# Two-layer graph network: y copied earlier in the turn, slot matrix made a turn ahead, part of the set-up reordered

### What does this kernel compute?

```python
h = relu(layernorm(x))
x = x + segment_sum over edges of (h[src] @ weight[type16]), by dst
h = relu(layernorm(x))
rel_weights = einsum('rb,bio->rio', coeff, basis)
agg = segment_sum(h[src], dst * 32 + type32)
x = x + einsum('nri,rio->no', agg, rel_weights) / max(in_degree, 1) + h @ self_weight + bias
```

### Which lines change?

VectorE copies y of group A right behind send 3, ahead of send 4; group A's slot matrix of the next turn is made at the end of a turn. In layer 0 the two subtractions that split h move from VectorE to GpSimd, and accT is zeroed behind the first gathers. The senders' list and its offsets lie in another tile (`scratch`), so that the first transfer and the first offsets of a layer can be made before the turn table is there; the first one-hot keys of layer 0 are built ahead of the turn table, and TensorE turns the two rows for that table before it turns the keys.

```diff
-        srcB = flat[:, 0:SE]
+        srcB = scratch[:, 0:SE].bitcast(i32)
-        offset = flat[:, at:at + SE // 2].bitcast(bf16)
+        offset = scratch[:, SE:SE + SE // 2].bitcast(bf16)
...
                     sp.wait_ge(s_store_sorted, 32)
-                    sp.wait_ge(s_codeT, 1)
-                    sp.wait_ge(s_srows, 1)
+                    sp.wait_ge(s_w1ps, 1)
                 else:
                     sp.wait_ge(s_offset[0], total + 1)
                     sp.sem_inc(s_fetch, 1)
-                total = load_total(sp, l)
-                sp_turn.first()
+                    sp.wait_ge(s_selfps, 1)
...
                 broadcast_senders(0, 0)
+                if l == 0:
+                    sp.wait_ge(s_srows, 1)
+                total = load_total(sp, l)
+                sp_turn.first()
...
-            nc.gpsimd.memset(accT[:, :], 0.0).then_inc(s_zeroed[0], 1)
+            def remainder(c):
+                pool.wait_ge(s_hi[0], c + 1)
+                nc.gpsimd.tensor_tensor(chunk(h, c), chunk(h, c), chunk(h3, c)[:, :, 0, 0:D], ALU.subtract)\
+                    .then_inc(s_rest[0], 1)
+
+            def lowest(c):
+                pool.wait_ge(s_mid[0], c + 1)
+                nc.gpsimd.tensor_tensor(chunk(h3, c)[:, :, 2, 0:D], chunk(h, c), chunk(h3, c)[:, :, 1, 0:D],
+                                        ALU.subtract).then_inc(s_lo[0], 1)
+
+            for c in range(NCH):
+                remainder(c)
+                if c > 0:
+                    lowest(c - 1)
+            lowest(NCH - 1)
...
                     gather_group(b, GT)
+
+                if l == 0:
+                    nc.gpsimd.memset(accT[:, :], 0.0).then_inc(s_zeroed[0], 1)
...
+                def sender_offsets(n):
+                    act.wait_ge(s_srcB[l], n * 16 + 16)
+                    nc.scalar.activation(offset, srcB, ACT.Identity, bias=first[:, :]).then_inc(s_offset[l], 1)
+
+                sender_offsets(0)
                 if l == 0:
                     act.wait_ge(s_codeps, 1)
...
-                sender_offsets(0)
                 total = load_total(act, l)
...
             pe.wait_ge(s_code, 1)
+            for a in range(2):
+                last = nc.tensor.matmul(ps_srows[:, a * P:a * P + SP2], sbase[0:SP2, a:a + 1], ident[0:SP2, 0:SP2],
+                                        start=True, stop=True)
+            last.then_inc(s_srowps, 1)
             for j in range(ST):
...
-                    if c > 1:
+                    if l == 1 and c > 1:
                         remainder(l, c - 2)
-                    if c > 2:
+                    if l == 1 and c > 2:
                         lowest(l, c - 3)
...
             dve.sem_inc(s_code, 1)
+            def first_hots(l):
...
+                for b in range(2):
+                    group_keys(l, b, b, 0)
+                dve.wait_ge(s_keyw[l], 2)
+                for b in range(2):
+                    for k in range(HOTS):
+                        build_hots(l, b, k)
+
+            first_hots(0)
             dve.wait_ge(s_srowps, 1)
...
+                first_slots(0, 0, 0, 0)
                 with dve.Fori(0, total) as q:
...
                     next_send(3)
+                    take_y(q, 0)
                     next_send(4)
-                    first_slots(q, 0, i, w)
+                    next_key(3)
                     dve.wait_ge(s_hot[l], q * (2 * HOTS) + HOTS)
-                    group_keys(0, ni * 2, nw)
+                    group_keys(l, 0, ni * 2, nw)
                     dve.wait_ge(s_keyw[l], q * 2 + 3)
                     next_hots(0, 0)
-                    take_y(q, 0)
-                    next_key(3)
                     add_group(q, 0, *spans[0])
...
                     take_y(q, 1)
                     add_group(q, 1, *spans[1])
                     add_block(q, w, base)
+                    first_slots(q + 1, 0, ni, nw)
                     dve_turn.go()
```

More of the change, by code:

```diff
@@ L192, in two_layer_gnn_kernel @@
         at += 3 * D
-        offset = flat[:, at:at + SE // 2].bitcast(bf16)
-        assert at + SE // 2 <= 5 * SE
+        offset = scratch[:, SE:SE + SE // 2].bitcast(bf16)
+        assert at <= 5 * SE
         nat = [onehot[0:G, 0, :], aggs[0:G, :], onehot[0:G, 1, :],
@@ L709, in _ @@
                     act.wait_ge(s_srows, 1)
-                def sender_offsets(n):
-                    act.wait_ge(s_srcB[l], n * 16 + 16)
-                    nc.scalar.activation(offset, srcB, ACT.Identity, bias=first[:, :]).then_inc(s_offset[l], 1)
-                sender_offsets(0)
                 total = load_total(act, l)
@@ L815, in _ @@
             last.then_inc(s_codeps, 1)
[L816 to L819, removed]
             pe.wait_ge(s_codeT, 1)
@@ L1024, in remainder @@
                 dve.wait_ge(s_hi[l], c + 1)
-                if l == 1:
-                    dve.wait_ge(s_hTps, c + 1)
+                dve.wait_ge(s_hTps, c + 1)
                 nc.vector.tensor_tensor(chunk(h, c), chunk(h, c), chunk(h3, c)[:, :, 0, 0:D], ALU.subtract)\
@@ L1047, in layernorm @@
                     variance(l, c)
-                    if c > 1:
+                    if l == 1 and c > 1:
                         remainder(l, c - 2)
-                    if c > 2:
+                    if l == 1 and c > 2:
                         lowest(l, c - 3)
                 scale(l, NCH - 1)
[L1053 to L1057, removed]
+                if l == 1:
+                    remainder(l, NCH - 2)
+                    lowest(l, NCH - 3)
+                    remainder(l, NCH - 1)
+                    lowest(l, NCH - 2)
+                    lowest(l, NCH - 1)
             layernorm(0)
@@ L1182, in _, with group_keys, build_hots @@
             dve.sem_inc(s_code, 1)
+            def group_keys(l, b, g, w):
+                nc.vector.scalar_tensor_tensor(
+                    keyw[:, b, :, :],
+                    wtab[:, bass.ds(w, 1)].rearrange("p (a e) -> p a e", a=1).broadcast_to([P, GT, 8]),
+                    float(-KEYS[l]),
+                    keyT[l][:, bass.ds(g, 1), :].rearrange("p a (c e) -> p (a c) e", e=1).broadcast_to([P, GT, 8]),
+                    ALU.mult, ALU.add).then_inc(s_keyw[l], 1)
+            def build_hots(l, b, k):
+                cs = slice(k * HOTT, (k + 1) * HOTT)
+                nc.vector.tensor_tensor(
+                    hot_v[l][b][:, cs, :].rearrange("p c (k e) -> p c k e", e=8),
+                    iotaK[l][:, :, :, :].rearrange("p h r n -> p (h r n)")
+                    .rearrange("p (a k e) -> p a k e", a=1, e=8).broadcast_to([P, HOTT, KEYS[l] // 8, 8]),
+                    keyw[:, b, cs, :].rearrange("p c (a e) -> p c a e", a=1)
+                    .broadcast_to([P, HOTT, KEYS[l] // 8, 8]), ALU.is_equal).then_inc(s_hot[l], 1)
+            def first_hots(l):
+                dve.wait_ge(s_const, 7)
+                dve.wait_ge(s_rows, 3)
+                dve.wait_ge(s_keyT, 2)
+                dve.wait_ge(s_keypad, 3)
+                dve.wait_ge(s_srcT, 1)
+                for b in range(2):
[5 more added lines that the diff above has]
+            first_hots(0)
             dve.wait_ge(s_srowps, 1)
@@ L1216, in _ @@
                     layernorm(1)
+                if l == 1:
+                    dve.wait_ge(s_slothot[0], dve_spans.value() + total * 2 + 2)
                 nc.vector.memset(slotv[:, :], 0.0).then_inc(s_spanstep[l], 1)
@@ L1231, in _ @@
                 dve_spans.zero()
[L1233 to L1257, removed]
+                if l == 1:
+                    first_hots(1)
                 if l == 1:
@@ L1390, in next_hots @@
                         dve.wait_ge(s_tiles[l], q * (2 * UNITS) + (b * UNITS + unit_of[(k + 1) * HOTT - 1] + 1))
-                        build_hots(b, k)
+                        build_hots(l, b, k)
                     next_send(3)
+                    take_y(q, 0)
                     next_send(4)
-                    first_slots(q, 0, i, w)
+                    next_key(3)
                     dve.wait_ge(s_hot[l], q * (2 * HOTS) + HOTS)
-                    group_keys(0, ni * 2, nw)
+                    group_keys(l, 0, ni * 2, nw)
                     dve.wait_ge(s_keyw[l], q * 2 + 3)
                     next_hots(0, 0)
-                    take_y(q, 0)
-                    next_key(3)
                     add_group(q, 0, *spans[0])
@@ L1425, in _ @@
                     dve.wait_ge(s_hot[l], q * (2 * HOTS) + 2 * HOTS)
-                    group_keys(1, ni * 2 + 1, nw)
+                    group_keys(l, 1, ni * 2 + 1, nw)
                     dve.wait_ge(s_keyw[l], q * 2 + 4)
```

### What does the profiler show before the change?

One profiled execution on the slowest core, in us unless ns is written; L12 is line 12 of the kernel. 1 busy time (PEld: TensorE's weight loads), 2 busy tenths in 40 slices (PEclk: granted clock), 3 DMA queues, 4 the chain that ended last, 5 costly groups with the idle time before them and its releaser, 6 DMA issues.

```text
span 3152.5 us, 110890 instructions
## 1 busy us (share of the span) xinstructions
PE 2749.9 (87%) x38795; PEld 2315.1 (73%) x38796; DVE 2027.1 (64%) x5792; ACT 838.2 (27%) x2138; POOL 2285.5 (72%) x2300
## 2 busy tenths in 40 slices
PE   3099989889988888888868999999999999999998
PEld 3077777777777777777757888888888888888887
DVE  8866665666666666665676666666666666666666
ACT  2022222222222222222232222222222222222222
POOL 5067777777777777777747777777777777777774
PEclk9998998998999999999979999999999999999999
DMA  4022222222222222222212222222222222222222
GB/s 126 9 62 59 60 59 59 60 59 59 60 59 59 59 59 64 61 59 56 58 62 53 58 58 58 59 59 59 59 58 58 59 59 59 59 58 58 59 59 59
DMA packets 94254, 187.17 MB, mean 59 GB/s; under 512 B 40720, under 2 KB 40726, under 8 KB 94080
## 3 DMA queue, kind: packets, MB, share of 16 engines
q0 software_dynamic: 71680, 113.68, 18.2%
q1 hardware_dynamic: 22555, 73.25, 6.9%
HBM read 179.65 MB, written 7.13 MB: 59 GB/s over the span
## 4 chain that ended last, share of the span: by engine, by line
PE 61%; DVE 10%; issue 10%; DVEq 9%; POOL 5%; DMA 4%; ACT 1%; ACTq 0%; SPq 0%; POOLq 0%
PE ps L908 22%; PE ps L924 17%; PE ps L888 8%; PE ps L876 5%; POOL gath L570 5%; PE ps L938 4%; DVEq L379 4%; DMA gath<-table,idx 3%; DVE swork L1273 3%; PE ps L898 2%; PE ps L929 1%; DVE swork L1137 1%; DVE swork L1138 1%; DVEq L361 1%; DVEq L1343 1%
## 5 line engine op out<-in xcount | busy, mean ns | idle before, releaser
L570 POOL DMA_INDIRECT gath<-table,idx x2240 | 2251.9, 1005 | 817.3 <-issue 655.8
L1273 DVE TENSOR_TENSOR swork<-swork,iotaT 128x768 bf16<-128x768 bf16 (+2 forms) x1804 | 819.1, 503 | 452.3 <-PE ps L908 228.4
L908 PE MATMUL ps<-h,swork 128*128 128x192 bf16 x9408 | 966.2, 254 | 1.5 <-DVE swork L1273 1.5
L908 PEld LDWEIGHTS ps<-h,swork 128*128 128x128 bf16 x9408 | 782.9, 100 | 97.0 <-issue 75.3
L924 PE MATMUL ps<-skeyhot,swork 128*64 128x288 bf16 x8064 | 659.2, 292 | 12.2 <-issue 12.2
L736 ACT ACTIVATE swork<-ps 128x192 bf16<-128x192 f32 x896 | 295.8, 330 | 1336.5 <-PE ps L908 1327.8
L876 PE MATMUL ps<-onehot,gath 128*64 128x112 bf16 (+1 forms) x10080 | 403.1, 216 | 161.8 <-DMA gath<-table,idx 112.4
L888 PE MATMUL ps<-W,aggs 65*70 65x65 f32 (+1 forms) x7168 | 512.5, 232 | 3.2
L876 PEld LDWEIGHTS ps<-onehot,gath 128*64 128x64 bf16 (+1 forms) x10080 | 359.8, 112 | 206.9 <-issue 181.4
L1286 DVE TENSOR_SCALAR skeyhot<-siotaK,skeys 128x576 bf16<-128x576 int16 (+1 forms) x902 | 421.3, 472 | 137.2 <-PE ps L924 131.5
L924 PEld LDWEIGHTS ps<-skeyhot,swork 128*64 128x64 bf16 x8064 | 390.9, 109 | 153.0 <-issue 123.1
(11 more groups left out here) (180 smaller groups left out, 917.4 us busy)
## 6 DMA issues: line engine op xcount, KB each, us to landing
swork<-sorted_src SPq DMA_DIRECT2D x114, 512.0 KB
gath<-table,idx POOLq DMA_INDIRECT x2240, 2.5
table<-h SPq DMA_DIRECT2D x10, 495.0 KB, 3.9
out_x<-h SPq DMA_DIRECT2D x5, 280.0 KB
xs<-in_x SPq DMA_DIRECT2D x1, 960.0 KB
onehot<-in_src SPq DMA_DIRECT2D x2, 275.0 KB
aggs<-in_dst SPq DMA_DIRECT2D x2, 275.0 KB
onehot<-in_edge_type SPq DMA_DIRECT2D x2, 275.0 KB
```

The source lines that it names most:

```text
L570: nc.gpsimd.indirect_dma_start(out=gath[:, b, c, 0:3 * DP], out_offset=None, in_=table[l], in_offset=bass.IndirectOffsetOnAxis(ap=idx[:, b ...
L908: last = nc.tensor.matmul(ps_pick[j % 2], sends[:, j % DEEP, t - c0, :], h3[:, t, :, 0:D], start=(t == c0), stop=(t == c1 - 1))
L1273: piece = nc.vector.tensor_tensor(sends[:, j % DEEP, t0 - c0:t1 - c0, :].rearrange("p t (k e) -> p t k e", e=8), offset[:, j * P:(j + 1) * ...
```

### How fast was the old version?

| | |
|---|---|
| median of 3 runs | 3165.22 us (3153.38 to 3169.33) |
| profiled execution | 3154.24 us, its span 3152.5 us |
| PE busy | 2749.9 us, 87% |
| POOL busy | 2285.5 us, 72% |
| DVE busy | 2027.1 us, 64% |
| ACT busy | 838.2 us, 27% |
| layer 0, 300 to 1580 us: PE waits for gathered rows | 94.8 us, 41 times |
| layer 0, 300 to 1580 us: PE waits for the copy of y | 11.4 us, 11 times |
| first pick of layer 0 starts at | 161.46 us |
| last scale of layer 0's layer norm ends; first edge work of DVE starts | 32.5 us; 36.28 us |

### What did the forecast say?

The prediction took GpSimd's gathers to bind, or nearly, in both layers. From 3,165 us it took 17 us for the second layer's turns and 11 us for the start: 3,137 us, 3,112 to 3,158 in 8 of 10 cases.

### Faster or slower?

The kernel now needs 0.87% more time.

The changed kernel took 3185.2 us (median of 7 runs, 3182.9 to 3192.7), the kernel before 3156.62 us (7 runs, 3148.69 to 3169.33): 1.0087 times before, with a 95% interval of 1.0065 to 1.0108. It is slower by 0.9%; 3,137 us were forecast.

A forecast was written before the change was run, and what follows sets the result against it.

The forecast's parts named there:

- Gathers bind, so the y copy buys little: Both layers: GpSimd's gathers bind or nearly; hiding TensorE's 55.0 us y wait gains 0.3 us a turn, 17 us over 56 turns.
- The gathers keep their length: Both layers: the sum of 3,137 us counted no change in the gathers' length, whose mean was 0.990 and 1.011 us.
- the sentence on the slower side: Both loops: VectorE's denser order after y slows 2,240 gathers by 0.02 us each, 45 us, giving 3,199 us; slower had 0.05.
- The start gains 11 us: Start's serial chain: h's splits leaving VectorE save 6 us, the senders' transfer and offsets going ahead of the turn table 4.9.

### Why was the prediction wrong?

**The main cause.** The change is 0.9% slower because GpSimd's gathers, which follow each other without a pause beyond 0.3 us, set the length of nearly every turn in both layers, and the new order of VectorE's work makes them longer on average. The 2,240 gathers took 2251.9 us before and 2292.6 us after, 40.7 us more, against 29.3 us more in the whole span, 5.3 us gained at the start included. (A second profile of the kernel before has 2266.9 us; it differs in the first layer, so what stands clear of such spread is the second layer, where the gathers took 81.8 and 83.1 us beyond 0.942 us each in the two profiles of before, and 109.2 after.) The part of the change that does it is the slot matrix made a turn ahead together with key 3 in front of the first one-hot keys: with these two put back and all the rest of the change kept, the gathers took 2232.4 us and the kernel 3128.7 us, 0.993 times before (0.9903 to 0.9957) where the change has 1.0087. That the gathers bind was tried by making nine a group instead of ten, with that part of the messages left out: the changed kernel fell from 3185.2 to 2925.23 us, and was then faster by 188 us than the kernel before with nine, 3113.59. TensorE's clock is no rival: in the second loop the granted clock fell from 1.00 of full speed (2.4 GHz) to 0.98, with stretches at 1.2 GHz, but each of the nine falls from 1820 to 2620 us came 1.5 to 4 us behind a wait of some 2.5 us for gathered rows, so it followed from the gathers.

**Gathers bind, so the y copy buys little.** The gathers do bind, but the size came out right by luck. The forecast was that TensorE's 55 us of waiting for y would vanish, and that 17 us of it would reach the end, because GpSimd waited up to 0.3 us a turn for TensorE and could give that up. The wait for y vanished. But GpSimd had no such slack: the 48 pauses put down to TensorE are 0.30 us each, like the 925 others, and all pauses together (282.2 + 14.6 us) with 983.39 us of gathers fill 1280.2 of 1,280 us. With the early copy of y as the only change the kernel took 3145.0 us, 0.9927 times before, and a turn of the second layer fell from 26.3 to 25.95 us, 0.4 us where 0.3 was forecast. All of that came from shorter gathers: 20 of them took 1.0 us beyond 0.942 us each, 1.4 before.

**The gathers keep their length.** This is the step that failed. The sum held the gathers at their old length and put a longer one into the sentence on the slower side alone, as VectorE's denser order after y: 0.02 us on each of 2,240 gathers, 45 us. They got 1023 - 1005 = 18 ns longer on average, 40.7 us in all, so that sentence named the outcome and nearly its size (3,199 us; measured 3185.2), while the forecast gave slower 5%. The rise of the mean between the layers, 0.990 to 1.011 us, already showed that the length is not fixed.

**What stretches a gather.** With no VectorE work beside it a gather took 0.94 us in both kernels. With four more bf16 comparisons of two inputs on VectorE a turn, gathers that began beside these took 1.165 us; with four more f32 sums of one input, 0.946 us. The begin counts most: in the second layer gathers that began while VectorE was idle took 0.944 us before and 0.945 after, those that began while it worked 1.047 and 1.098: fewer of them than before (693 for 769 of 1,120), but held longer. A gather that began when a two-input bf16 comparison had run for at least 0.04 us and had 0.2 us or more left was held up every time: all 367 of them before and all 408 after took over 1.0 us. It was held the longer the more was left: in the kernel before 1.07 us on average with 0.2 to 0.3 us left (154 gathers), 1.27 with 0.4 to 0.5 (113), 1.40 with more than 0.5 (58). With the slot matrix and key 3 put back, only 451 began while VectorE worked, 1.066 us on average.

The Trainium skill, page "SBUF — State Buffer", section "SBUF: two separate sides", says that VectorE and GpSimd share one pair of SBUF ports under an exclusive lock, and that descriptors for a transfer issued by GpSimd can't be written while VectorE's operation holds it; it names VectorE's two-port modes, and for two SBUF inputs the case of a GpSimd operation that reads SBUF. The traces agree that VectorE's kind of work decides, and the hold grows with what is left of the operation; which port is held they do not show. The same section tells of a probe in which neither `tensor_tensor` nor `tensor_reduce` stalled such a transfer. Here the sums, a `tensor_reduce`, did not (0.946 us), but the comparisons, a `tensor_tensor` with two inputs, did (1.165 us), and the measurement decides.

**The start gains 11 us.** Right in its direction, off in size: the picks came onto the chain of waits 5.3 us earlier. The ten splits of h were 7.3 us on VectorE and were booked as 6, the senders' transfer and offsets as 4.9. On GpSimd they run beside VectorE's layer norm and first edge work: two scalings took 1.78 and 1.79 us instead of 0.83, one subtraction 5.15 instead of 1.50, 5.6 us lost again, a term that the sum did not have. The subtraction stood still while GpSimd's splits ran, as this timeline of the changed kernel shows (start us, length us, engine, line, work):

```profile
33.35 1.42 POOL L563 TENSOR_TENSOR h<-h 128x640 f32<-128x640 f32 x1
33.69 5.14 DVE L1089 TENSOR_TENSOR aggs<-aggs,tmin 112x1280 f32<-112x1280 int32 x1
34.72 2.75 POOL L568 TENSOR_TENSOR h<-h 128x640 bf16<-128x640 f32 x2
```

It began at 33.69 us and ended at 38.83, 1.36 us after GpSimd's last split ended at 37.47, about its own length. The same section of the Trainium skill says that whichever of the two begins first has the pair for its whole instruction; the rows agree for the split that began at 33.35, but the two splits from 34.72 on began behind the subtraction and still went ahead of it. The senders' transfer and offsets, 3.75 and 1.16 us, did leave the chain of waits.

**What stays open.** Which of the two moves, the slot matrix or key 3, does the harm was not tried, nor why that order lets more gathers begin under VectorE's work than with the two put back; VectorE's total work hardly changed (2027.1 us before, 2026.8 after). The changed kernel with VectorE's old order took 1.0006 times before, its start gain eaten by a second layer whose gathers took 113.6 us beyond 0.942 us each (81.8 and 83.1 in two executions of the kernel before); why the set-up part does that is open as well. So is the second layer of the kernel before with nine gathers a group, which took longer than with ten (1521.8 us for 1478.2 from its first gather to its last).

### What carries over to other kernels?

Where one engine's stream binds back to back, look at the mean length of its instructions beside their shortest: a mean above it can be time that another engine takes from it, as here, and an order that frees the second engine in line can lengthen the first. Then look at what the other engine runs at the moment when each of them begins, not only at how much it works. When an order is changed in a loop like this, try its moves one by one: here the copy of y alone won 0.7%, and two small moves that came with it lost 1.6% in the changed kernel. Work moved off a busy engine to one that shares something with it is to be priced on both.

### What did the runs show of the hardware?

- A gather on GpSimd takes 0.94 us undisturbed, with 0.30 us ahead of it, and up to 1.87 us in the second layer of the changed kernel past its first turn. Bf16 comparisons of two inputs on VectorE hold it up (1.165 us on average), f32 sums of one input don't (0.946 us), nor does one-input 16-bit work (0.944 us).
- What counts most is VectorE's work at the gather's begin: 0.944 us in the second layer when VectorE is idle then, 1.07 with 0.2 to 0.3 us left of a two-input comparison that had run for at least 0.04 us, 1.27 with 0.4 to 0.5 us left (kernel before).
- The two engines can settle into a fixed place against each other: in the second layer of the kernel before all turns from the sixth on took 26.3 to 26.4 us, with the early y alone 25.9 to 26.1 us from the third on, while in the changed kernel they went from 26.2 to 27.8 us.
- The kernel before has no single time: two of its profiled executions differ by 15.0 us, and by 15.0 us in their gathers (2251.9 and 2266.9 us).
